# Attention scores in 32-row tiles with shared PSUM banks, on eight Trainium2 cores

## The chip, the cores and the metric

The kernel runs on the 8 NeuronCores of one Trainium2 chip. The time is the device time of the slowest core in microseconds. A core has TensorE (PE in the profile, its weight loads are PEld), VectorE (DVE), ScalarE (ACT), GpSimd (POOL) and SyncE (SP, which here only issues DMAs). Each has its own instruction queue, runs it in order, and waits at semaphores. TensorE writes to PSUM, which has eight banks of 512 float32 columns on 128 partitions.

## What is computed

Two residual blocks on x of shape (32, 128, 48, 48). The second one is the attention that the change touches: 8 heads of 16, 64 landmarks, 2304 tokens an image.

```python
x = x + L0_conv(_gn(x), ...)          # a dynamic convolution, not touched
x = x + L1_conv(_gn(x), ...)          # attention:
q, k, v = heads(seq @ w_qkv);  q = q * 16 ** -0.5
q_land, k_land = means of q and k over 36 tokens each      # 64 landmarks
attn1 = softmax(q @ k_land.T)         # 2304 x 64 a head
attn2 = softmax(q_land @ k_land.T)    # 64 x 64
attn3 = softmax(q_land @ k.T)         # 64 x 2304
out = attn1 @ pinv(attn2, 6 iterations) @ (attn3 @ v)
out = out + conv(v, res_kernel)       # 33 taps along the tokens
out = (heads joined) @ w_out + b_out
```

## The kernel before

Three phases follow each other, with a barrier between them. `phase_conv` does the convolution for all images on every core. `phase_pinv` iterates the pseudo-inverses. `phase_attention` does the attention of the core's own four images, b = 0 to 3, one after another. Each engine's order is written out by hand, and semaphores count the steps. For b = 0 to 2 "follows" is true: while an image is worked on, the next image's q, k, v, landmark maxima and residual convolution are made in between. The last image has none of that.

An image has two loops.

- **Score steps**, u = 0 to 8, two tiles of 128 tokens each. `scores3` (L1573) puts the shift (a matmul of ones with `land_shift`, L1582) and the products k x QBD (L1585) into two banks. The heads lie in two halves of 64 rows, so two tiles of the array work at once. Even steps use banks 0 and 1, odd steps 4 and 5. ScalarE takes the exponential (`exp3`, L1480). `token_max` (L1611) makes products in bf16, whose negated maxima VectorE writes to M1 (L1388). `values3` (L1595) multiplies the exponentials of the step before with V into bank 2. `token_shift` (L1631) transposes three tiles of M1 when they are there, in five of the nine steps. GpSimd adds up one tile of each step for the denominators (L1367), VectorE the other (L1447).
- **Chunks**, c = 0 to 5, of 384 tokens. `scores1` (L1644, L1647) works in two rounds g, each for half of the pairs of heads, both into banks 0 and 1, so the second round waits for the exponential of the first (`exp1`, L1488). `project` (L1706, L1704) makes k, v and q of the next image. `landmark_max` (L1716) makes four products, one a pair of heads, for VectorE's maxima (L1397). `values1` (L1678, L1680) makes numerator and denominator of chunk c-1 in banks 2 and 3, for the last chunk in 0 and 1. VectorE divides (`normalise`, L1413 and L1415) and adds the residual (L1418). `turn_residual` (L1688) and `project_out` (L1696) use banks 4 and 5, and VectorE's `finish` (L1424) adds the result to x.

In chunk 0 a chain runs from the sums (`sums3`, L1604) over 1/den (L1402), a transpose (L1656), the ScalarE copy `wbd` (L1533), `pinv_values` (L1666) and the copy `W2` (L1538). After the chunks come eight `residual` products (L1619, L1620) and `landmark_shift`.

All products of the next image and the token maxima take turns in two auxiliary banks, 6 and 7. The lists `own` and `nxt` give the order, and `aux` (L1274) makes entry n use bank n % 2. So each product waits until the engine that reads the one but last has finished.

On ScalarE a chunk's order is: exponential of round 0, two copies of k (L1513, L1514), copy of v (L1510), exponential of round 1, two copies of q.

Of the kernel before, what the change touches and what calls it, by code (L numbers as in the profile page):

```python
# [19 lines left out]
NH, DH = 8, 16  # L20
# [30 lines left out]
HALF = 64  # L51
M1_N = HALF + 4

# [24 lines left out]
def build(nc, x, tables, weights, skew, consts, out):  # L78

    with ExitStack() as whole:  # L80
# [36 lines left out]
        QBDb, land_shift = sb(whole, "QBDb", [128, NH, LM], BF16), sb(whole, "land_shift", [HALF + 1, 4 * LM], BF16)  # L117
# [6 lines left out]
        M1 = sb(whole, "M1", [128, NT, M1_N])  # L124
        QBD, KBD, KBDb = sb(whole, "QBD", [128, 4, LM]), sb(whole, "KBD", [128, 4, LM]), sb(whole, "KBDb", [128, NH, LM], BF16)
        IAb, ONb, hm4 = sb(whole, "IAb", [128, 4, LM], BF16), sb(whole, "ONb", [128, 128], BF16), sb(whole, "hm4", [128, 4])
# [5 lines left out]
def phase_conv(nc, g):  # L132
# [8 lines left out]
    with ExitStack() as ph:  # L141
# [367 lines left out]
        def _(act):  # L509
# [85 lines left out]
            def landmark_shift():  # L595

                for j in range(2):
                    bank, before = USE["m3t", j]
                    act.wait_ge(d_ready[bank], before + 1)
                    a.copy(land_shift[HALF * j:HALF * j + 1, :], PS[0:1, bank, 0:4 * LM]).then_inc(d_free[bank], 1)  # L600
# [317 lines left out]
def phase_pinv(nc, g):  # L918
# [8 lines left out]
    with ExitStack() as ph:  # L927
# [38 lines left out]
        def _(pool):  # L966
# [7 lines left out]
            for n in range(TICKS):  # L974
                j = n % SLOTS
                wait(q_here, count(n))
                p.tensor_scalar(flat(V[j]), flat(Q[j]), 3.25, 1.0, ALU.mult, ALU.mult).then_inc(v_here, 1)
                if n % 2 == 0:
                    attention_constants(p, K, n // 2, *(g[name] for name in ("hmask", "QL", "KL", "M1", "IAb", "ONb", "hm4", "QBD", "KBD", "KBDb")))
# [194 lines left out]
def attention_constants(p, K, step, hmask, QL, KL, M1, IAb, ONb, hm4, QBD, KBD, KBDb):  # L1174
# [6 lines left out]
    elif step in (3, 4):  # L1181
        rows = slice(HALF * (step - 3), HALF * (step - 3) + 4)
        p.tensor_copy(IAb[rows, :, :], K[rows, K_IA:K_IA + 256].rearrange("p (h m) -> p h m", h=4))
    elif step in (5, 6):
        g = step - 5
        p.tensor_copy(hm4[HALF * g:HALF * (g + 1), :], K[HALF * g:HALF * (g + 1), K_HM + 4 * g:K_HM + 4 * (g + 1)])
    elif step == 7:
        spread_heads(p, QBD, QL[:, 0:1, :], hm4[:])
    elif step == 8:
        spread_heads(p, KBDb, KL[:, 0:1, :], hmask)  # L1190
    elif step == 9:
        spread_heads(p, KBD, KL[:, 0:1, :], hm4[:])
# [13 lines left out]
def phase_attention(nc, g):  # L1206
# [13 lines left out]
    VH, M1, IAb, ONb, hm4 = (g[n] for n in ("VH", "M1", "IAb", "ONb", "hm4"))  # L1220
    with ExitStack() as ph:
# [11 lines left out]
        SUM3 = [idle[:, NH * LM * j:NH * LM * (j + 1)] for j in range(2)]  # L1233
# [16 lines left out]
        summed, sums_ready = [s(f"b_summed{j}") for j in range(2)], s("b_sums_ready")  # L1250
        pool_gate = s("b_pool_gate")
        NB = NT // 2
        SIMS = NB + NCH * 2
        S3 = 4 * LM
# [11 lines left out]
        for c in range(NCH):  # L1266
            nxt += [("k", c), ("v", c), ("m3", c * PAIRS), ("q", c)] + [("m3", c * PAIRS + p) for p in range(1, PAIRS)]
# [14 lines left out]
        def sim_first(u):  # L1282

            return 0 if u % 2 == 0 else 4

        def nd_banks(c):

            return (2, 3) if c < NCH - 1 else (0, 1)
# [21 lines left out]
        def _(pool):  # L1310
# [6 lines left out]
            def spread(dst, src, n, heads, rows):  # L1317

                shape = [rows.stop - rows.start, heads.stop - heads.start, LM]
                return p.tensor_tensor(dst, src[rows, n:n + 1, :].to_broadcast(shape),  # L1320
                                       hmask[rows, heads].unsqueeze(2).to_broadcast(shape), ALU.mult)

            def spread4(dst, src, n):

                shape = [128, 4, LM]
                return p.tensor_tensor(dst[:], src[:, n:n + 1, :].to_broadcast(shape), hm4[:].unsqueeze(2).to_broadcast(shape), ALU.mult)

# [7 lines left out]
            def next_landmarks(b):  # L1335

                n = b + 1
                wait(sim_ready, b * SIMS + NB)
                spread4(QBD, QL, n)
                p.drain()  # L1340
                spread(QBDb[:], QL, n, slice(0, NH), slice(0, 128)).then_inc(qbd_ready, 1)
                bank, before = aux(b, ("m1", NT - 1))
                wait(aux_ready[bank], before + 1)
                spread(KBDb[:], KL, n, slice(0, NH), slice(0, 128)).then_inc(kbdb_ready, 1)
# [6 lines left out]
                wait(sim_ready, b * SIMS + SIMS)  # L1351
                spread4(KBD, KL, n).then_inc(kbd_ready, 1)
# [4 lines left out]
            def add_tile(b, u):  # L1357
# [3 lines left out]
                wait(sim_done, b * SIMS + (u + 1))  # L1361
                tile = E3[:, 2 * (u % 2), :]
                if u == 0:
                    last = p.tensor_copy(SUM3[0], tile)
                else:
                    p.drain()
                    last = p.tensor_tensor(SUM3[0], SUM3[0], tile, ALU.add)  # L1367
                last.then_inc(summed[0], 1)
# [11 lines left out]
        def _(dve):  # L1380
            v = nc.vector

            def token_max(b, tt):
# [4 lines left out]
                v.tensor_reduce(bass.AP(groups.tensor, groups.offset, [list(groups.ap[0]), [HALF, 2], [1, 4]]),  # L1388
                                PS[:, AUX[bank], :].rearrange("p (g h m) -> p g h m", g=2, h=4), axis=AX.X, op=ALU.max,
                                negate=True).then_inc(aux_free[bank], 1)  # L1390

            def landmark_max(b, c):

                for p in range(PAIRS):
                    bank, before = aux(b, ("m3", c * PAIRS + p))
                    dve.wait_ge(aux_ready[bank], before + 1)
                    v.tensor_reduce(pm3[:, p, c:c + 1], PS[:, AUX[bank], 0:CW], axis=AX.X, op=ALU.max).then_inc(aux_free[bank], 1)  # L1397
# [467 lines left out]
```

## Time and profile before

| | us |
|---|---|
| median of three runs (lowest, highest) | 800.41 (799.66, 801.14) |
| the profiled execution | 801.07 |
| its span on the slowest core, core 3 | 799.3 |
| spans of the other cores | 787.5 to 798.0 |

| engine, core 3 | busy us | share of the span |
|---|---|---|
| TensorE | 698.0 | 87% |
| VectorE | 605.2 | 76% |
| ScalarE | 522.4 | 65% |
| GpSimd | 391.4 | 49% |

The attention begins at 462 us. The score steps of its images start at 462.08, 551.80, 637.10 and 722.41 us. A share over the span mixes the stages, so the attention is read by stages, and inside a stage in order of time. A number in the column of an engine is the time in which it worked. PEclk is the granted TensorE clock as a share of full speed.

### The profile page before, as it was taken

The numbers are of one execution on the slowest core, as the hardware profiler recorded it, in microseconds if no ns is written. First come the engines' busy times: TensorE is split into PE (matmuls) and PEld (weight loads), VectorE is DVE, ScalarE is ACT, GpSimd is POOL, SyncE is SP. The second block draws the span as 40 slices with busy tenths as digits, with TensorE's granted clock in tenths as the row PEclk, the third lists the DMA queues.
The fourth block names the chain that finished last, engine by engine and source line by source line (L and its number), as shares of the span: only waits on it lengthen the run. The fifth ranks groups of instructions, "written<-read, shape, count | busy, mean of one in ns | idle before, by whom it ended". The sixth has DMA issues, their size and how long they took to land. (4 is left out here: it accounts for less than half of the span.)

```text
span 799.3 us, 16686 instructions; the slowest of 8 cores (787.5 to 799.3 us)
## 1 busy us (share of the span) xinstructions
PE 698.0 (87%) x6190; PEld 376.8 (47%) x6190; DVE 605.2 (76%) x1199; ACT 522.4 (65%) x1159; POOL 391.4 (49%) x357
## 2 busy tenths in 40 slices
PE   0998888889898989867799899999999999999885
PEld 0444444444444444444488844445444544445431
DVE  2698888888888888766389957676858685786566
ACT  3599998999999999764489835543554365534320
POOL 3488888888888888645055325110531044103200
PEclk9999999999999999999999979999999999999887
DMA  8243332523333331000000000001000010001001
GB/s 267 98 173 116 109 114 98 165 113 121 120 119 120 120 119 61 1 1 2 0 1 1 2 1 1 1 1 60 2 1 1 18 44 1 1 1 60 2 1 59
DMA packets 7936, 45.86 MB, mean 57 GB/s; under 512 B 688, under 2 KB 2736, under 8 KB 3376
## 3 DMA queue, kind: packets, MB, share of 16 engines
q1 hardware_dynamic: 7856, 44.79, 15.8%
q8 instruction: 50, 0.82, 0.4%
q14 instruction: 30, 0.25, 0.1%
HBM read 40.07 MB, written 4.72 MB: 56 GB/s over the span
## 5 line engine op out<-in xcount | busy, mean ns | idle before, releaser
L714 PE MATMUL PS<-c_FP,c_Wd 128*64 128x288 f32 x768 | 108.0, 416 | 0.7 <-ACT c_FP L544 0.7
L349 DVE SCALAR_TENSOR_TENSOR X<-PS,c_bias_o,X 128x576 f32<-128x576 f32 x128 | 98.3, 802 | 1.8 <-PE PS L683 1.8
L1488 ACT ACTIVATE E<-PS 128x768 f32<-128x768 f32 x48 | 38.9, 811 | 74.9 <-PE PS L1647 74.9
L368 DVE TENSOR_REDUCE c_raw<-X 128x3 f32<-128x768 f32 x96 | 86.9, 929 | 0.2 <-issue 0.2
L254 POOL TENSOR_TENSOR c_hx<-X 128x1152 f32<-128x1152 f32 x32 | 84.2, 2632 | 3.8 <-DVE c_wcs L381 3.5
L701 PE MATMUL PS<-X,c_wcs 128*32 128x384 f32 (+1 forms) x768 | 78.4, 498 | 1.0 <-ACT c_FP L544 0.2
L261 POOL TENSOR_TENSOR c_sum<-X 128x1152 f32<-128x1152 f32 x31 | 71.0, 2290 | 4.9 <-issue 4.6
L1413 DVE RECIPROCAL rec<-PS 128x384 f32<-128x384 f32 x24 | 61.2, 2549 | 16.0 <-PE PS L1680 16.0
L1367 POOL TENSOR_TENSOR E<-E 128x512 f32<-128x512 f32 x32 | 45.4, 1419 | 55.1 <-ACT E L1480 55.1
L1480 ACT ACTIVATE E<-PS 128x1024 f32<-128x1024 f32 x36 | 36.9, 1024 | 52.4 <-DVE E L1447 24.1
L518 ACT ACTIVATE junk<-X 128x2304 bf16<-128x2304 f32 x32 | 68.8, 2149 | 2.1 <-DMA X<-in_x 1.3
L714 PEld LDWEIGHTS PS<-c_FP,c_Wd 128*64 128x64 f32 x768 | 52.0, 137 | 35.2 <-ACT c_FP L544 3.4
L1397 DVE TENSOR_REDUCE pm<-PS 128x1 f32<-128x384 f32 x72 | 38.2, 554 | 39.7 <-PE PS L1716 39.7
L529 ACT ACTIVATE junk<-X 128x2304 bf16<-128x2304 f32 x32 | 67.7, 2115 | 0.0
L544 ACT ACTIVATE c_FP<-PS,c_fb 128x384 f32<-128x384 f32 x96 | 53.9, 604 | 17.1 <-PE PS L701 17.0
L1388 DVE TENSOR_REDUCE M<-PS 128x8 f32<-128x512 f32 x72 | 46.3, 683 | 22.2 <-PE PS L1611 22.2
L267 POOL TENSOR_TENSOR c_sum<-c_sum 128x576 f32<-128x576 f32 x31 | 40.5, 1307 | 34.4 <-DVE c_wcs L381 34.1
L1200 POOL COPY VH<-X 32x384 f32<-32x384 f32 (+1 forms) x24 | 11.5, 478 | 92.3 <-ACT X L1510 90.8
L683 PE MATMUL PS<-c_Y,c_T 32*128 32x288 f32 x512 | 55.4, 446 | 1.3 <-DVE X L349 1.3
L570 ACT ACTIVATE c_ex<-PS,c_nmx 128x64 f32<-128x64 f32 x128 | 38.5, 313 | 21.3 <-DVE c_nmx L412 21.3
L1644 PE MATMUL PS<-X,KBD 64*128 64x384 f32 x192 | 45.7, 554 | 5.1 <-ACT E L1488 5.1
L1585 PE MATMUL PS<-QBD,X 64*128 64x256 f32 x288 | 42.8, 417 | 0.0
(203 smaller groups left out, 1595.7 us busy)
## 6 DMA issues: line engine op xcount, KB each, us to landing
X<-in_x SPq DMA_DIRECT2D x32, 1152.0 KB, 6.2
out<-X SPq DMA_DIRECT2D x3, 1152.0 KB, 4.2
out<-X SPq DMA_DIRECT2D x1, 768.0 KB, 3.3
c_T<-in_tables SPq DMA_DIRECT2D x1, 609.5 KB, 10.9
TM<-in_skew SPq DMA_DIRECT2D x1, 512.0 KB, 8.5
TNP<-in_skew SPq DMA_DIRECT2D x1, 384.0 KB, 10.2
out<-X SPq DMA_DIRECT2D x1, 384.0 KB, 2.3
K<-in_consts SPq DMA_DIRECT2D x1, 377.0 KB, 8.7
```

The source lines that it names most:

```text
L254: p.tensor_tensor(hx[:], X[:, u % XRING, 0:N // 2], X[:, u % XRING, N // 2:N], ALU.add).then_inc(x_half, 1)
L261: p.tensor_tensor(sum1[:], seg[:, :, 0:SEG // 2], seg[:, :, SEG // 2:SEG], ALU.add)
L349: v.scalar_tensor_tensor(out_rows(X1[:, b % MINE, :], half, par), PS[:, O_BANK + par:O_BANK + par + 3:2, 0:YCOLS].rearrange("p h (i w) -> ...
L368: v.tensor_reduce(raw2[:, n % 2, KK * k:KK * (k + 1)], part, axis=AX.XY, op=ALU.max)
L518: a.activation(junk[:, int(u == 1)], src, ACT.Square, scale=N ** -0.5, accum_out=st[:, u % 2, 2:3])
L529: a.activation(junk[:, 1], src, ACT.Square, scale=N ** -0.5, accum_out=st[:, b % 2, 3:4]).then_inc(x1_squared, 1)
L544: a.activation(FP[:, per * c:per * (c + 1), 1:WW + 1], PS[:, f_bank(c), F_COLS[c]].rearrange("p (i w) -> p i w", w=WW), ACT.Relu, bias=fb[ ...
L683: last = mm(PS[:, O_BANK + q, 0:YCOLS], wfz[rows, q, :], Y[rows, b % 2, YCOLS * half:YCOLS * (half + 1)], start=True, stop=True)
L701: last = mm(dst[:, WW * (first - per * c):WW * (last_ - per * c)], wcs[:, m % 2, :], rows[:, r0:r0 + 2 * (last_ - first) - 1:2, :], start= ...
L714: last = mm(PS[64 * h:64 * (h + 1), Y_BANK + half, Y_COLS], Wd[:, m % 2, 64 * dx:64 * (dx + 1)], FP[:, i0:i0 + 2 * per - 1:2, dx:dx + WW], ...
L1388: v.tensor_reduce(bass.AP(groups.tensor, groups.offset, [list(groups.ap[0]), [HALF, 2], [1, 4]]), PS[:, AUX[bank], :].rearrange("p (g h m) ...
L1413: v.reciprocal(rec[:], PS[:, den, 0:CW])
```

## The change

Scores are now made for four pairs of heads at once, each pair in its own 32 rows of the array and its own bank, 0 to 3. Each score step uses all four banks, so `scores3` of a step waits for the exponential of the step before. `scores1` has one round a chunk in place of two. Numerator and denominator move to banks 4 and 5, which the score steps use for the values and sums of attn3. VectorE's half of the sums becomes four matmuls with ones a step in `values3`. M1 is bf16 and is turned by a matmul with a bf16 identity. In the chunks of an image that another follows, later work borrows the score banks once the exponentials have read them: the transposed residual and the output projection banks 0 and 1, the third and fourth landmark product banks 2 and 3. `values1` of a chunk runs at its end in place of in the middle of the next one, and ScalarE takes the second exponential before the copy of v. The last image has a loop of its own.

```diff
-HALF = 64
-M1_N = HALF + 4
+ROWS = 32
+M1_N = 3 * ROWS + 2
-        M1 = sb(whole, "M1", [128, NT, M1_N])
-        QBD, KBD, KBDb = sb(whole, "QBD", [128, 4, LM]), sb(whole, "KBD", [128, 4, LM]), sb(whole, "KBDb", [128, NH, LM], BF16)
+        M1 = sb(whole, "M1", [128, NT, M1_N], BF16)
+        QBD, KBD, KBDb = sb(whole, "QBD", [128, 2, LM]), sb(whole, "KBD", [128, 2, LM]), sb(whole, "KBDb", [128, NH, LM], BF16)
...
-            nxt += [("k", c), ("v", c), ("m3", c * PAIRS), ("q", c)] + [("m3", c * PAIRS + p) for p in range(1, PAIRS)]
+            nxt += [("k", c), ("v", c), ("m3", c * PAIRS), ("q", c), ("m3", c * PAIRS + 1)]
```

VectorE's new chunk loop:

```diff
+            def chunks(b):
+                for c in range(NCH):
+                    if c >= 1:
+                        add_residual(b, c - 1, True)
+                    landmark_max(b, c, (0, 1))
+                    if c >= 1:
+                        finish(b, c - 1, True)
+                    landmark_max(b, c, (2, 3))
+                    normalise(b, c)
...
```

ScalarE's order and the new constant:

```diff
                 for c in range(NCH):
-                    for g in range(2):
-                        exp1(b, c, g)
-                        if follows and g == 0:
-                            project(b, "k", c)
-                            project(b, "v", c)
+                    exp1(b, c, 0)
+                    if follows:
+                        project(b, "k", c)
+                    exp1(b, c, 1)
+                    if follows:
+                        project(b, "v", c)
...
+            for p in range(PAIRS):
+                last = a.copy(IAb[ROWS * p:ROWS * p + 2, :, :], K[0:2, K_IA:K_IA + 2 * LM].rearrange("p (h m) -> p h m", h=2))
```

TensorE: the score steps, the sums at the end of `values3`, `scores1` and the two chunk loops:

```diff
             def scores3(b, u):
-                if u >= 2:
-                    pe.wait_ge(sim_done, b * SIMS + (u - 1))
+                if u >= 1:
+                    pe.wait_ge(sim_done, b * DONE + u)
...
-                    for j, rows in enumerate(row_half):
-                        last = mm(PS[:, first + j, S3 * t:S3 * (t + 1)], kT[rows, 128 * (2 * u + t):128 * (2 * u + t + 1)],
+                    for p, rows in enumerate(pair_rows):
+                        last = mm(PS[:, p, S3 * t:S3 * (t + 1)], kT[rows, 128 * (2 * u + t):128 * (2 * u + t + 1)],
...
+                for p, rows in enumerate(pair_rows):
+                    last = mm(PS[rows, SUM_BANK, 0:128], K[:, K_ON:K_ON + 32], E3[:, 2 * (u % 2) + 1, 128 * p:128 * (p + 1)],
+                              start=(u == 0), stop=False)
...
+            def scores1(b, c, follows):
...
+                pe.wait_ge(sim_done, b * DONE + NB + 2 * c)
+                if c == 1:
+                    pe.wait_ge(w2_ready, b + 1)
+                if c >= 1 and follows:
+                    for j in range(2):
+                        pe.wait_ge(pair_free[j], b * NCH + c)
+                if c >= 2 and follows:
+                    pe.wait_ge(fin, b * NCH + (c - 1))
...
+            def chunks(b):
+                for c in range(NCH):
+                    scores1(b, c, True)
+                    if c == 0:
+                        token_shift(b, NCH - 1)
+                        sums3(b)
+                    pe.wait_ge(xn_ready, b * NCH + (c + 1))
+                    project(b, "k", c)
+                    project(b, "v", c)
+                    if c == 0:
+                        turn_wt(b)
+                    else:
+                        turn_residual(b, c - 1, True)
+                    landmark_max(b, c, 0)
+                    project(b, "q", c)
+                    if c >= 1:
+                        project_out(b, c - 1, True)
+                    landmark_max(b, c, 1)
+                    if c == 0:
+                        pinv_values(b)
+                    landmark_max(b, c, 2)
+                    landmark_max(b, c, 3)
+                    values1(b, c)
+                for h in range(2):
+                    residual(b, h)
+                turn_residual(b, NCH - 1, True)
...
+            def last_chunks(b):
+                for c in range(NCH):
+                    scores1(b, c, False)
+                    if c == 0:
+                        token_shift(b, NCH - 1)
+                        sums3(b)
+                        turn_wt(b)
+                        pinv_values(b)
+                    if c >= 1:
+                        values1(b, c - 1)
+                        turn_residual(b, c - 1, False)
+                    if c >= 2:
+                        project_out(b, c - 2, False)
...
```

## Rows read from the trace of the kernel before

**Rows 1.** Busy time by stretch: start:end, length, busy us per engine, PEclk, DMA.
```profile
551.80:577.78 25.98, 24.95 (x268) 12.72 (x267) 20.75 (x27) 14.81 (x20) 10.85 (x9) 1.00 0.12 47
577.78:637.10 59.32, 57.41 (x358) 28.91 (x354) 40.04 (x53) 26.93 (x55) 11.33 (x18) 1.00 0.00 1
748.39:796.53 48.14, 36.72 (x238) 13.64 (x234) 28.51 (x29) 10.53 (x15) 1.34 (x1) 0.84 0.04 17
753.50:763.80 10.30, 9.26 (x49) 3.78 (x51) 1.31 (x1) 1.89 (x3) 0.00 (x0) 0.50 0.01 2
```
**Rows 2.** Timeline of TensorE, two score steps: start us, length, engine, line, operation.
```profile
559.29 0.39 PE L1582 MATMUL PS<-land_shift,ONb 1*128 1x512 bf16 x2
...
562.37 0.39 PE L1582 MATMUL PS<-land_shift,ONb 1*128 1x512 bf16 x2
562.69 1.13 PE L1585 MATMUL PS<-QBD,X 64*128 64x256 f32 x8
563.75 0.60 PE L1611 MATMUL PS<-KBDb,junk 128*128 128x512 bf16 x2
564.29 0.64 PE L1595 MATMUL PS<-E,X 128*32 128x128 f32 x16
564.87 0.39 PE L1582 MATMUL PS<-land_shift,ONb 1*128 1x512 bf16 x2
```
**Rows 3.** Timeline of ScalarE, one exponential of a score step.
```profile
560.79 1.02 ACT L1480 ACTIVATE E<-PS 128x1024 f32<-128x1024 f32 x1 [0.65 <-PE PS L1585]
```
**Rows 4.** Line 683 of the conv stage: count, least/median/most ns, first and last start.
```profile
L683 PE MATMUL PS<-c_Y,c_T x512: 398/401/505, 31.4 to 345.0; 32*128 32x288 f32 x171
```
**Rows 5.** Timeline of TensorE, one chunk.
```profile
600.22 0.92 PE L1644 MATMUL PS<-X,KBD 64*128 64x384 f32 x4
...
602.84 0.92 PE L1644 MATMUL PS<-X,KBD 64*128 64x384 f32 x4
...
603.96 0.34 PE L1716 MATMUL PS<-junk,QBDb 128*128 128x384 bf16 x1
604.13 0.81 PE L1706 MATMUL PS<-X,W 128*128 128x384 f32 x2
604.87 0.85 PE L1678 MATMUL PS<-E,W 128*32 128x384 f32 x8
...
606.30 0.34 PE L1716 MATMUL PS<-junk,QBDb 128*128 128x384 bf16 x1
606.47 0.49 PE L1688 MATMUL PS<-K,X 128*128 128x128 f32 x3
...
607.45 0.49 PE L1716 MATMUL PS<-junk,QBDb 128*128 128x384 bf16 x2
607.87 0.59 PE L1644 MATMUL PS<-X,KBD 64*128 64x384 f32 x2
```
**Rows 6.** Timeline of ScalarE, the same chunk.
```profile
601.45 0.81 ACT L1488 ACTIVATE E<-PS 128x768 f32<-128x768 f32 x1 [3.24 <-PE PS L1647]
602.28 0.49 ACT L1513 ACTIVATE X<-PS 128x384 f32<-128x384 f32 x1
...
603.04 0.48 ACT L1510 COPY X<-PS 128x384 f32<-128x384 f32 x1
```
**Rows 7.** Timeline of VectorE, the same chunk.
```profile
601.11 2.55 DVE L1413 RECIPROCAL rec<-PS 128x384 f32<-128x384 f32 x1
603.73 0.56 DVE L1415 TENSOR_TENSOR Y<-PS,rec 128x384 f32<-128x384 f32 x1
...
604.85 0.61 DVE L1424 SCALAR_TENSOR_TENSOR X<-PS,W,X 128x384 f32<-128x384 f32 x1
605.38 0.55 DVE L1397 TENSOR_REDUCE pm<-PS 128x1 f32<-128x384 f32 x1
```
**Rows 8.** Timeline of VectorE, two reciprocals of the last image; four more repeat them.
```profile
773.97 2.56 DVE L1413 RECIPROCAL rec<-PS 128x384 f32<-128x384 f32 x1 [1.39 <-PE PS L1680]
...
779.72 2.56 DVE L1413 RECIPROCAL rec<-PS 128x384 f32<-128x384 f32 x1 [1.39 <-PE PS L1680]
```

More of the change, by code:

```diff
@@ L599, in landmark_shift @@
                     act.wait_ge(d_ready[bank], before + 1)
-                    a.copy(land_shift[HALF * j:HALF * j + 1, :], PS[0:1, bank, 0:4 * LM]).then_inc(d_free[bank], 1)
+                    for p in range(2):
+                        row = ROWS * (2 * j + p)
+                        last = a.copy(land_shift[row:row + 1, :], PS[0:1, bank, 128 * p:128 * (p + 1)])
+                    last.then_inc(d_free[bank], 1)
             def last_rounds(t):
@@ L978, in _ @@
                 if n % 2 == 0:
-                    attention_constants(p, K, n // 2, *(g[name] for name in ("hmask", "QL", "KL", "M1", "IAb", "ONb", "hm4", "QBD", "KBD", "KBDb")))
+                    attention_constants(p, K, n // 2, *(g[name] for name in ("hmask", "QL", "KL", "M1", "ONb", "IDb", "QBD", "KBD", "KBDb")))
         @block.vector
@@ L1171, in spread_heads, with attention_constants @@
     return p.tensor_tensor(dst[:], src.to_broadcast(shape), mask.unsqueeze(2).to_broadcast(shape), ALU.mult)
-def attention_constants(p, K, step, hmask, QL, KL, M1, IAb, ONb, hm4, QBD, KBD, KBDb):
+def attention_constants(p, K, step, hmask, QL, KL, M1, ONb, IDb, QBD, KBD, KBDb):
     p.drain()
@@ L1180, in attention_constants @@
         p.memset(ONb[:], 1.0)
[L1181 to L1189, printed above, removed]
+    elif step == 3:
+        p.tensor_copy(IDb[:], K[:, K_ID:K_ID + 128])
+    elif step == 4:
+        spread_heads(p, QBD, QL[:, 0:1, :], K[:, K_DM:K_DM + 2])
+    elif step == 5:
         spread_heads(p, KBDb, KL[:, 0:1, :], hmask)
-    elif step == 9:
-        spread_heads(p, KBD, KL[:, 0:1, :], hm4[:])
+    elif step == 6:
+        spread_heads(p, KBD, KL[:, 0:1, :], K[:, K_DM:K_DM + 2])
     p.drain()
@@ L1630, in token_shift @@
                 for j in range(TPC):
[L1631 removed]
+                    last = mm(PS[0:M1_N, AUX[bank], 128 * j:128 * (j + 1)], M1[:, TPC * c + j, :], IDb[:], start=True, stop=True)
                 last.then_inc(aux_ready[bank], 1)
[L1634 to L1648 removed]
@@ new lines, in scores1 @@
+            def scores1(b, c, follows):
+                bank, before = aux(b, ("m1t", c))
+                pe.wait_ge(aux_free[bank], before + 1)
+                pe.wait_ge(sim_done, b * DONE + NB + 2 * c)
+                if c == 0:
+                    if b > 0:
+                        pe.wait_ge(kbd_ready, b)
+                    else:
+                        pe.wait_ge(ia_ready, 1)
+                if c == 1:
[5 more added lines that the diff above has]
+                    pe.wait_ge(fin, b * NCH + (c - 1))
+                cols = slice(CW * c, CW * (c + 1))
+                for p, rows in enumerate(pair_rows):
+                    mm(PS[:, p, 0:CW], KBD[rows].rearrange("p h m -> p (h m)"), qT[rows, cols], start=True, stop=False)
+                for p in range(PAIRS):
+                    rows = slice(ROWS * p, ROWS * p + 2)
+                    last = mm(PS[:, p, 0:CW], IAb[rows].rearrange("p h m -> p (h m)"), tok_shift[rows, cols], start=False, stop=True)
```

282 lines of the change are left out of this document (119 added, 163 removed).

## The prediction

> **What bounds the kernel now.** I read the busy times by stage first [rows 1]. They cover image 1's steps (9 score steps), its chunks with their tail (6 chunks, then the residual matmuls), the last image's chunks, and a stretch of those at low clock. In the first two TensorE is busy 24.95 of 25.98 us and 57.41 of 59.32 us at granted clock 1.00, the upper of its two levels (2.4 GHz). No other engine comes near, so TensorE is the bound there. In the last image's chunks it has 36.72 of 48.14 us at 0.84. That stage is a chain of waits. For 10.30 us of it the clock is 0.50, the lower level (1.2 GHz).
>
> Then I read TensorE in order of time. A score step takes 2.50 us (562.37 to 564.87), or 3.08 us where a token-shift transpose is due (559.29 to 562.37) [rows 2]. A chunk takes 7.65 us (600.22 to 607.87), with no wait longer than the pipeline's own gaps [rows 5]. The last image repeats every 5.75 us (773.97 to 779.72) [rows 8].
>
> **The score steps, part by part.** Now a step's scores take 1.38 us (562.37 to 563.75): 0.32 for the two 512-column ones-matmuls and 1.06 for the four products, each two passes, two tiles at a time [rows 2]. After the change four 32-row tiles run side by side, each over half the columns. Halving the column time (0.21 of 0.32, 0.86 of 1.06) and keeping the rest (weight load, switch) gives 0.21 + 0.63 = 0.84; with weight loads that may show I take 0.87. That removes 0.51 us. The bound above is nothing removed (tiles one pair after another); below, half of 1.38 removed. The conv stage has such a row: 32 x 128 tiles, four to an output half, with median 401 ns for 288 columns [rows 4]. That is near enough to take concurrency as given.
>
> Added per step: four ones-matmuls for the sums. The value products now in that place take 0.57 us (564.29 to 564.87) for four passes of four tiles [rows 2], so two more passes cost about 0.22 us. The turn of M1 goes from three f32 transposes to three bf16 matmuls: 0.58 (3.08 less 2.50) becomes about 0.43, with bounds of 0.3 and 0.58. VectorE loses its tile addition, and sums3 half its matmuls.
>
> TensorE's step is then 2.50 - 0.51 + 0.22 = 2.2 us, or 2.6 us with a turn.
>
> The four banks are no longer doubled: scores3 of step u waits for the exponential of u-1. That closes a loop: scores 0.87, the last matmul's pipeline about 0.1, exponential 1.02 [rows 3], signals 0.1. It makes 2.1 us, 0.1 under TensorE's own step, so I cost the wait at nothing except in step 0, where no values stand beside it (2.1). If the exponential slips by more than 0.1 us, each step grows by the excess. Behind this wait stand the token maxima, values and turns, and for the maxima VectorE. Nine steps: 2.1 + 3 x 2.2 + 4 x 2.6 + 3.4 for the last, whose own values follow its turn = 22.5, against 25.98. That saves 3.4 us an image, or 13.7 for four; image 0 takes the same, its clock stretch staying.
>
> **The chunks of images 0 to 2.** One score round replaces two: 1.12 us (602.84 to 603.96) goes, so TensorE's own work falls to 6.5 us. But the order around it changes. I walk one chunk from the start of its scores, with durations from [rows 5 to 7] and 0.05 for a signal:
> - TensorE: scores to 1.12; k and v to 2.62, where the second round starts now; turn of the residual to about 2.95; first landmark product to 3.1.
> - ScalarE: exponential of pairs 0 and 1 at 1.23 to 2.04; k copies 0.76 to 2.82; exponential of pairs 2 and 3 to 3.6; v copy 0.48, to 4.05. Until now v was copied before the second exponential.
> - TensorE: q needs the auxiliary bank that v leaves, so it waits from 3.1 to 4.1. Queued behind it: q 0.74 to 4.84, output projection 0.65 (two thirds of the 0.98 that turn and projection take together) to 5.5, second landmark product, whose result comes 0.34 later, 5.87.
> - VectorE: second landmark maximum, finish, third and fourth maximum, about 0.5 each after overlap, to 7.9.
> - The next scores need the banks of pairs 2 and 3, which that last maximum frees: 7.9.
>
> They wait for two things more that cost nothing: `fin` of chunk c-2, which VectorE signals before that maximum, and the exponentials, done at 3.6. Behind the wait stand k and v, and so all that ScalarE does for the next chunk. The values of this chunk end at 7.4 and cover nothing of the rest. VectorE's reciprocal and multiplication, 2.55 + 0.56, and the residual addition 0.56 run while the next chunk's scores, k and v go on: ready at about 3.7, before the 4.84 at which the projection needs them. So a chunk takes 7.9 us in place of 7.65, although TensorE has 1.1 us less to do. The bounds are 6.5 (no wait binds) and 8.5 (each signal 0.1 later).
>
> Chunk 0 has its values inside now, plus the chain sums, 1/den, transpose, wbd, pinv, W2 in TensorE's order: walked the same way, 8.4. Then 4 x 7.9, and 7.4 up to chunk 5's values. The tail keeps eight residuals, one turn and projection and the shift, some 9.3 us of matmul, with the third residual waiting for the ScalarE copy that waits for the turn, and land_shift now four copies: 10.5. Sum: 8.4 + 31.6 + 7.4 + 10.5 = 57.9, against 59.32. It saves 1.4 us, 4.2 for three images.
>
> After packing, the bound here is whoever empties PSUM [rows 6, 7]. The Trainium skill says so as a rule (TensorEngine Tiling (Array Packing), PSUM Bottleneck): once TensorE is sped up by tiles, the copy out can take over. By TensorE alone the chunk would be 6.5 us.
>
> **The last image.** Its period of 5.75 is scores, exponential, scores, values, turn, projection in series. With one round, TensorE's 3.8 us fall below a loop that was hidden: reciprocal 2.56, multiplication ending 3.2 after its start, then values 1.43 into the same two banks and 0.15 of signals: 4.8 us. Five periods save 4.7. The start (scores of both rounds, pinv, low clock) gains about 1.1. In sum 5.8 saved. The last chunk no longer has banks of its own, which the 4.8 contains.
>
> **Smaller edits.** The store queue and GpSimd's order stay. Constants: fewer GpSimd steps, in gaps of the iteration; nothing. M1 in bf16, QBD and KBD halved: off the path. Four copies of IAb on ScalarE before the first exponential: at most 1 us, hidden by the barrier and the first scores; 0.5 if not.
>
> **Sum.** 13.7 + 4.2 + 5.8 = 23.7 us off the profiled execution's 801.07, which is 777.4. That execution lies 0.66 above the median of the three runs, 800.41, so I forecast 776.7.
>
> **The rivals.**
> 1. TensorE stays the bound in the chunks (6.5 us): 15 steady chunks less 1.4 is 21 us more, 756. For it: everything else has slack in sum. Against it: q and v share a bank by the alternation of `aux`. 5%.
> 2. The clock falls in chunk 0, which now holds waits for 1/den, v and W2 without the second round between. It fell in just that chain of the last image and stayed at 0.50 for 10.30 us [rows 1]. It costs half of that less the 1.1 of slack, about 4 us an image: 789. 20%.
> 3. Tiles overlap incompletely. The columns (0.54 of a step, some 0.8 of a chunk's 1.12) take a third longer than forecast: 36 x 0.18 + 15 x 0.27 = 10 us back, 787. 10%. The Trainium skill has such a measurement (TensorE: Matmul & The Clock Gate, Measured speedup vs the span model): 3.07 times for four row tiles. The row of the conv stage speaks for full overlap [rows 4].
> 4. Slower: the waits of the chunk loop (about 1.4 of 7.9 us) bring the clock down there. At the low level its 6.5 us of work become some 12.4, a chunk 4.5 us longer. The time is above 800.41 once 6 of 18 chunks are hit; at 8 it is 813. Against it: outside the low stretch TensorE is busy only 27.5 of 37.8 us of the last image's chunks, and the mean clock of 0.84 leaves no more than 5 us at the lower level there [rows 1]. 7%.
> 5. The change doesn't do what it says: tiles run two at a time. Scores save nothing: 36 x 0.5 and, with chunks at 9.0, 15 x 1.1 = 35 us are given back, 811. 3%.
>
> **How the numbers follow.** The forecast has 52%, within 768 to 783. Cases 1, 2 and 3 (35%) are faster too. 3% is for no change, since gains might be eaten by waits on both sides. Under 0.2%, 1.6 us, this kernel can't be told from no change. The range that leaves out the far ends of 1, 4 and 5 and holds 2 and 3 is 765 to 792. Faster 0.87, same 0.03, slower 0.10.
>
> **What would show it.** In the changed profile: score steps at 2.2 and 2.6 us; q waiting about 1 us for ScalarE's v copy; scores1 waiting for VectorE's last landmark maximum; chunks at 7.9; the last image's reciprocals 4.8 us apart; granted clock 1.00 through images 1 and 2. I am wrong if a chunk's wait has another releaser or TensorE shows no waits, if steps stay at 2.5, or if the clock row drops in the chunks.

## The result and the profile after

The changed kernel takes 767.19 us (median of four runs, 766.79 to 767.95) against 800.03 for the kernel before: ratio 0.9589, 95% interval 0.9572 to 0.9605. The forecast was 776.7. Some executions, of the kernel before and of three kernels below (e2_max1_last, e4_sums_on_vector, e12_one_row_tile), run longer at a lower clock on one half of the cores or more; the ratios leave them out. The profiled execution took 767.95 us with a span of 766.1, where the one before had 801.07 and 799.3.

Busy time by stretch, changed kernel (columns as in [rows 1]): score steps of image 0, score steps of image 1, its chunks with the tail, the last image's chunks; then the first stretch at the lower clock level (1.2 GHz) in the first and in the last of these.

```profile
462.51:485.67 23.16, 22.14 (x429) 13.73 (x429) 11.60 (x18) 16.25 (x24) 10.88 (x10) 0.85 0.01 2
544.02:564.21 20.19, 19.57 (x431) 12.43 (x430) 11.60 (x18) 15.47 (x21) 10.51 (x9) 1.00 0.01 2
564.21:622.55 58.34, 50.64 (x350) 27.38 (x347) 38.43 (x52) 26.18 (x56) 9.25 (x18) 1.00 0.05 21
721.27:763.36 42.09, 27.71 (x230) 11.40 (x226) 26.82 (x27) 9.98 (x15) 0.25 (x1) 0.89 0.05 19
...
463.90:470.70 6.80, 5.89 (x72) 3.33 (x76) 2.76 (x5) 3.44 (x5) 1.88 (x2) 0.50 0.01 2
726.70:730.10 3.40, 3.33 (x24) 1.27 (x28) 0.00 (x0) 1.31 (x2) 0.00 (x0) 0.50 0.02 5
```

The same view of the kernel before for image 0, which stands in no group ahead:

```profile
462.08:492.49 30.41, 29.46 (x268) 14.26 (x268) 20.46 (x26) 15.15 (x20) 10.70 (x10) 0.83 0.01 1
464.00:474.20 10.20, 10.20 (x63) 4.40 (x61) 5.41 (x8) 4.08 (x6) 3.14 (x3) 0.53 0.00 0
```

Against [rows 1], image 1's score steps went from 25.98 to 20.19 us, its chunks with the tail from 59.32 to 58.34, the last image from 48.14 to 42.09. Image 0's steps went from 30.41 to 23.16, more than the others, since the low stretch there is 6.80 us long in place of 10.20. In the chunks the clock stays at 1.00. The attention starts 0.43 us later (462.51, before 462.08). The same stages of the other images repeat image 1's within 0.02 us, so the sum is 7.25 + 3 x 5.79 + 3 x 0.98 + 6.05 - 0.43 = 33.2 us, the difference of the spans.

TensorE in order of time through a score step with the tail of a turn ahead of it (changed kernel; columns as in [rows 2]):

```profile
552.21 0.37 PE L1632 MATMUL PS<-IDb,M 128*98 128x128 bf16 x3
552.52 0.29 PE L1580 MATMUL PS<-land_shift,ONb 1*128 1x256 bf16 x4
552.63 0.62 PE L1583 MATMUL PS<-QBD,X 32*128 32x128 f32 x16
553.19 0.60 PE L1612 MATMUL PS<-KBDb,junk 128*128 128x512 bf16 x2
553.72 0.65 PE L1595 MATMUL PS<-E,X 128*32 128x128 f32 x16
554.18 0.40 PE L1598 MATMUL PS<-E,K 128*32 128x128 f32 x8
554.52 0.29 PE L1580 MATMUL PS<-land_shift,ONb 1*128 1x256 bf16 x4
```

Read from start to start: scores 0.67 us (552.52 to 553.19), maxima 0.53, values and sums 0.80, together 2.00; the turn takes 0.3, by which its step is 2.30 long. The scores had taken 1.38 [rows 2].

The chunks: TensorE, ScalarE and VectorE in order of time, changed kernel, with what ended the idle time in brackets. The last TensorE row and the last three VectorE rows are from the last image.

```profile
588.29 0.93 PE L1654 MATMUL PS<-X,KBD 32*128 32x384 f32 x8 [0.55 <-DVE pm L1387]
...
592.26 0.91 PE L1716 MATMUL PS<-X,W 128*128 128x384 f32 x2 [0.66 <-ACT X L1501]
...
596.29 0.60 PE L1654 MATMUL PS<-X,KBD 32*128 32x384 f32 x4 [0.55 <-DVE pm L1387]
...
739.16 0.85 PE L1686 MATMUL PS<-E,W 128*32 128x384 f32 x8 [1.25 <-DVE Y L1404]
```
```profile
591.02 0.82 ACT L1479 ACTIVATE E<-PS 128x768 f32<-128x768 f32 x1
591.71 0.50 ACT L1501 COPY X<-PS 128x384 f32<-128x384 f32 x1
```
```profile
594.02 0.56 DVE L1384 TENSOR_REDUCE pm<-PS 128x1 f32<-128x384 f32 x1 [1.74 <-PE PS L1728]
594.49 0.61 DVE L1416 SCALAR_TENSOR_TENSOR X<-PS,W,X 128x384 f32<-128x384 f32 x1
595.02 1.01 DVE L1387 TENSOR_REDUCE pm<-PS 128x1 f32<-128x384 f32 x2
...
735.82 2.56 DVE L1402 RECIPROCAL rec<-PS 128x384 f32<-128x384 f32 x1 [1.05 <-PE PS L1688]
738.46 0.56 DVE L1404 TENSOR_TENSOR Y<-PS,rec 128x384 f32<-128x384 f32 x1
...
756.57 2.56 DVE L1402 RECIPROCAL rec<-PS 128x384 f32<-128x384 f32 x1 [1.71 <-PE PS L1688]
```

A chunk takes 8.00 us (588.29 to 596.29). q waits 0.66 us for ScalarE's v copy, which stands behind the second exponential; the scores wait 0.55 us for VectorE's last landmark maximum, which stands behind `finish`. In the last image the values wait for the multiplication after the reciprocal; its reciprocals are 4.89 us apart, except for the last, which follows after 6.07 us (750.50 to 756.57): the values ahead of it run at the lower clock level (granted clock 0.50 from 754.0 to 757.4).

### The profile page after: what moved, and what is told of

It is laid out like the page before. It is cut to its first block and busy times, and to the rows that moved or that the text cites. A ratio compares the mean times of both kernels' runs of the same rounds, so it can differ in the third digit from the quotient of the medians.

```text
span 766.1 us, 17847 instructions; the slowest of 8 cores (759.9 to 766.1 us)
## 1 busy us (share of the span) xinstructions
PE 646.5 (84%) x6806; PEld 369.3 (48%) x6806; DVE 562.4 (73%) x1163; ACT 522.3 (68%) x1171; POOL 381.5 (50%) x354
## 5 line engine op out<-in xcount | busy, mean ns | idle before, releaser
L1374 DVE TENSOR_REDUCE M<-PS 128x8 bf16<-128x512 f32 x72 | 46.4, 686 | 47.7 <-PE PS L1612 47.7
L1353 POOL TENSOR_TENSOR E<-E 128x512 f32<-128x512 f32 x32 | 40.6, 1268 | 33.3 <-ACT E L1471 33.3
L1716 PE MATMUL PS<-X,W 128*128 128x384 f32 x72 | 32.9, 538 | 11.3 <-ACT X L1501 11.3
L1384 DVE TENSOR_REDUCE pm<-PS 128x1 f32<-128x384 f32 x36 | 19.9, 553 | 29.3 <-PE PS L1728 29.3
L980 POOL TENSOR_SCALAR V<-Q 128x512 f32<-128x512 f32 x24 | 20.1, 837 | 42.5 <-DVE Q L1041 22.7
```

Of the source, the lines that this page charges most:

```text
L1716: last = mm(PS[:, AUX[bank], 0:CW], wq if what == "q" else wk, XN[:, cols], start=True, stop=True)
```

## The experiments

Each kernel was timed in three rounds beside the kernel before; the ratio is to that one. The stages are those of image 1 in the profile: score steps, then chunks with tail. Where no base is named, it is the changed kernel.

| kernel | us | ratio, 95% interval | steps | chunks |
|---|---|---|---|---|
| changed | 767.19 | 0.9589 (0.9572 to 0.9605) | 20.19 | 58.34 |
| e1_v_before_exp | 756.78 | 0.9464 (0.9425 to 0.9503) | 20.18 | 54.50 |
| e2_max1_last | 763.19 | 0.9534 (0.9508 to 0.9559) | 20.18 | 55.85 |
| e3_both_orders | 751.22 | 0.9391 (0.9364 to 0.9418) | 20.19 | 52.69 |
| e4_sums_on_vector | 782.07 | 0.9765 (0.9739 to 0.9790) | 22.83 | 59.29 |
| e5_no_tile_sums | 762.42 | 0.9525 (0.9499 to 0.9550) | 19.19 | 58.33 |
| e6_turn_f32 | 773.28 | 0.9644 (0.9591 to 0.9698) | 21.01 | 58.51 |
| e7_same_tile_twice | 771.59 | 0.9644 (0.9619 to 0.9669) | 21.27 | 58.52 |
| e8_ones_last | 770.94 | 0.9639 (0.9621 to 0.9658) | 21.04 | 58.36 |
| e9_vector_for_gpsimd | 773.42 | 0.9654 (0.9618 to 0.9689) | 20.45 | 58.60 |
| e10_last_copies | 746.08 | 0.9327 (0.9305 to 0.9349) | 20.18 | 52.70 |
| e11_turn_first | 747.39 | 0.9337 (0.9296 to 0.9379) | 20.19 | 51.99 |
| e12_one_row_tile | 917.78 | 1.1490 (1.1467 to 1.1513) | 61.44 | 58.49 |

**The two waits of a chunk.** ScalarE's order:

```diff
                     project(b, "k", c)
+                    project(b, "v", c)
                 exp1(b, c, 1)
-                if follows:
-                    project(b, "v", c)
```

> ScalarE copies v before the second exponential of a chunk, as it did before the change; nothing else moves. In the changed kernel q waits 0.66 us for that copy and the next scores 0.55 us for VectorE's last landmark maximum. My theory: q's wait is a link of the chain that sets the chunk, so it goes in full: chunk 8.00 becomes 7.35 us, q shows no wait, the scores' wait stays near 0.55; 15 steady chunks x 0.66 and some 0.5 for each chunk 0 make 11 us, time 756. Rival: VectorE's own order (reciprocal, multiplication, addition, maxima) sets the chunk; the wait moves from q to the projection or to the second maximum and the chunk stays at 7.9 to 8.0, time 766.

A chunk takes 7.29 us (581.73 to 589.02). q starts without a wait; the scores' wait stays. TensorE, same view as above:

```profile
581.73 0.93 PE L1653 MATMUL PS<-X,KBD 32*128 32x384 f32 x8 [0.55 <-DVE pm L1387]
...
585.00 0.91 PE L1715 MATMUL PS<-X,W 128*128 128x384 f32 x2
...
589.02 0.93 PE L1653 MATMUL PS<-X,KBD 32*128 32x384 f32 x8 [0.55 <-DVE pm L1387]
```

VectorE's order:

```diff
-                landmark_max(b, c, (0, 1))
+                landmark_max(b, c, (0,))
                 if c >= 1:
                     finish(b, c - 1, True)
-                landmark_max(b, c, (2, 3))
+                landmark_max(b, c, (2, 3, 1))
```

> VectorE takes the second landmark maximum, which lies in an auxiliary bank, after finish and the maxima of pairs 2 and 3, whose banks the next scores need. My theory: finish begins when the projection lands, about 0.7 us earlier, so the banks are free before TensorE is done and the scores' wait of 0.55 us goes: chunk 7.45 us, q's wait stays 0.66; 17 chunks x 0.55 make 9 us, time 758. Rival: the maxima are bound by when their products come, so the order on VectorE changes nothing: chunk 8.0, time 767; or k's next auxiliary bank now comes late and the chunk is 8.1 or more.

A chunk takes 7.37 us: the scores' wait is gone, q's 0.66 stays.

```profile
584.39 0.93 PE L1654 MATMUL PS<-X,KBD 32*128 32x384 f32 x8
...
588.37 0.91 PE L1716 MATMUL PS<-X,W 128*128 128x384 f32 x2 [0.66 <-ACT X L1501]
...
591.77 0.60 PE L1654 MATMUL PS<-X,KBD 32*128 32x384 f32 x4
```

The stage is 2.49 us shorter, 7.5 in three images and not the 9 expected: chunk 0 and the stretch from chunk 5 on gain nothing. The profiled execution took 761.29, 6.7 less than the changed kernel's, with a last image 1.0 us longer, which the edit doesn't touch; the median of 763.19 fell by 4 only. What took the rest is not shown.

Both edits together:

> Both reorderings. My theory: both waits go and TensorE's own work sets the chunk: 8.00 - 0.66 - 0.55 = 6.8 us, 18 x 1.2 = 21 us, time 746. Rival one: VectorE, whose work is 6.26 us of a chunk, becomes the bound through reciprocal to projection: chunk 7.1 to 7.3, time 753. Rival two: without waits the granted clock falls below 1.00 in the chunks, which then show TensorE rows longer by the same share; chunk 7.0 and up although no wait is left.

Both waits go and nothing regular takes their place: 6.79 us a chunk, but for one of 7.14 in image 1. The time fell by 16 us where 21 were expected, since chunk 0 and the stretch from chunk 5 on gain only 0.6 us each. Its stage of image 1 (windows view), TensorE now busy 50.80 of 52.69 us at clock 1.00:

```profile
558.08:610.77 52.69, 50.80 (x350) 26.70 (x347) 38.47 (x52) 26.41 (x56) 9.24 (x18) 1.00 0.06 24
```

So the two waits are two links of one chain, each worth its own length, and beneath them TensorE is the bound.

**The sums on TensorE.** Undone, with VectorE's tile addition as before the change:

```diff
...
                     token_max(b, 2 * u + 1)
+                    if u:
+                        add_tile(b, u - 1)
+                add_tile(b, NB - 1)
...
-                for p, rows in enumerate(pair_rows):
-                    last = mm(PS[rows, SUM_BANK, 0:128], K[:, K_ON:K_ON + 32], E3[:, 2 * (u % 2) + 1, 128 * p:128 * (p + 1)],
-                              start=(u == 0), stop=False)
...
```

> The sums part undone: VectorE adds its half of the tiles again and TensorE's four ones-matmuls a step go. TensorE's step falls from 2.00 to 1.67 us (1.97 with a turn), VectorE's rises from 1.29 to 1.98, the loop of scores and exponential stands at some 1.95. My theory: the step stays at 2.0 us for another reason, the steps with a turn fall from 2.30 to 2.05, and the time is 763 to 767, so that this part of the change brought nothing. Rival: the sums on TensorE are needed because VectorE's 1.98 us are a series with waits between: step 2.2 to 2.3, time 775.

Both expectations were too low: 782. Five of image 1's nine steps take 2.2 or 3.0 us, since the exponential of a step waits for both additions of two steps before. VectorE and GpSimd in order of time:

```profile
552.68 0.69 DVE L1441 TENSOR_TENSOR E<-E 128x512 f32<-128x512 f32 x1
...
555.08 1.50 DVE L1441 TENSOR_TENSOR E<-E 128x512 f32<-128x512 f32 x1
```
```profile
552.78 1.74 POOL L1353 TENSOR_TENSOR E<-E 128x512 f32<-128x512 f32 x1 [1.66 <-ACT E L1486]
554.76 1.27 POOL L1353 TENSOR_TENSOR E<-E 128x512 f32<-128x512 f32 x1 [0.24 <-ACT E L1486]
```

The addition that starts first takes its usual 0.69 or 1.27 us, and the other one waits for it: GpSimd's from 554.76 ends at 556.03, VectorE's from 555.08 at 556.58, 0.14 us before the 556.72 that it would take if it had begun when the other ended. The Trainium skill has a rule on this (SBUF — State Buffer, Who interferes with whom): a VectorE instruction with two SBUF inputs contends with a GpSimd instruction that reads SBUF, over a port pair that is held as an exclusive lock. The rows agree to within 0.14 us. To tell this from a series on VectorE that is too long by itself, GpSimd's additions were given to VectorE:

```diff
...
             def image(b, follows):
 
-                for u in range(NB):
-                    add_tile(b, u)
                 if follows:
                     next_landmarks(b)
...
                     token_max(b, 2 * u + 1)
+                    if u:
+                        add_tile(b, u - 1)
+                add_tile(b, NB - 1)
```

> GpSimd adds no tiles; VectorE adds the half that GpSimd had, TensorE keeps its own half. With VectorE and GpSimd each adding a half the step rose to 2.2 and 2.97 us, and where their additions ran at the same time VectorE's took 1.50 us in place of 0.69 and GpSimd's 1.74 in place of 1.27. Theory one, it is these two disturbing each other: with VectorE alone every addition takes 0.69, VectorE has 1.98 us of work a step and the steps are 2.0 to 2.1 and 2.3, time 766 to 772. Theory two, VectorE's series of two maxima, drain and addition is too long by itself: steps 2.2 to 3.0 as there, time 778 or more.

Steps of 2.00 to 2.08 and 2.30 to 2.42, every addition of VectorE 0.69, behind the same two maxima as before: it is the two engines that disturb each other. The stage is 0.26 us longer than in the changed kernel; the whole time came out 1.4 above the upper end of the forecast.

```profile
554.47 0.69 DVE L1426 TENSOR_TENSOR E<-E 128x512 f32<-128x512 f32 x1
```

**The loop beneath the score step.** The four ones-matmuls of a step were left out:

```diff
-                for p, rows in enumerate(pair_rows):
-                    last = mm(PS[rows, SUM_BANK, 0:128], K[:, K_ON:K_ON + 32], E3[:, 2 * (u % 2) + 1, 128 * p:128 * (p + 1)],
-                              start=(u == 0), stop=False)
...
```

> Leaves out the sums of every second tile (TensorE's four ones-matmuls a step), so the denominators lack them; the sum of the other tiles by GpSimd stays. TensorE's step falls from 2.00 to 1.67 us, 1.97 with a turn; the loop of scores (0.67 and their end), exponential (1.02) and signals stays. Theory one, the loop was as long as TensorE's step: plain steps stay at 1.9 to 2.0 us, those with a turn become 1.97, 5 x 0.3 less an image, time 760. Theory two, TensorE alone set the step: 1.67 and 1.97 us, 9 x 0.33 less an image, time 755.

Plain steps take 1.89 us, steps with a turn 2.21. So the loop stands at 1.89, only 0.11 under TensorE's 2.00, and the step could give no more than that. Steps with a turn stayed above the 1.97 that both theories gave: the turn starts 0.14 us after VectorE's first maximum ends (543.10 to 543.24), and the next scores stand behind it.

**Where the scores' time went.** Three edits of `scores3`. The ones-matmuls behind the products:

```diff
-                for p in range(PAIRS):
-                    row = slice(ROWS * p, ROWS * p + 1)
-                    mm(PS[:, p, 0:2 * S3], ONb[row, :], land_shift[row, :].unsqueeze(1).to_broadcast([1, 2, S3]), start=True, stop=False)
...
+                for p in range(PAIRS):
+                    row = slice(ROWS * p, ROWS * p + 1)
+                    last = mm(PS[:, p, 0:2 * S3], ONb[row, :], land_shift[row, :].unsqueeze(1).to_broadcast([1, 2, S3]), start=False, stop=True)
```

> In each step's scores the four ones-matmuls follow the products in place of going ahead of them; the same sums. My forecast had 0.87 us for the scores, 0.67 were measured. Theory one: the f32 weights of the first product load beside the ones-matmuls, so the load that I had left standing does not show; with the products first it shows again, 0.1 to 0.2 us a step, 36 steps make 4 to 7 us, time 771 to 774. Theory two: the load hides just as well beside whatever runs ahead (sums or turn), and the time that I had left standing was column time all along: step 2.00, time 767.

Each step is 0.10 us longer:

```profile
551.14 0.73 PE L1580 MATMUL PS<-QBD,X 32*128 32x128 f32 x16
551.69 0.29 PE L1584 MATMUL PS<-land_shift,ONb 1*128 1x256 bf16 x4
551.91 0.60 PE L1612 MATMUL PS<-KBDb,junk 128*128 128x512 bf16 x2
```

Where it goes shows if the row of the 16 passes is cut short and the weight loads (PEld) are set beside it. The changed kernel (TensorE's view ends at 552.77), then this one (it ends at 551.35):

```profile
552.63 0.40 PE L1583 MATMUL PS<-QBD,X 32*128 32x128 f32 x8
552.52 0.54 PEld L1583 LDWEIGHTS PS<-QBD,X 32*128 32x128 f32 x16
```
```profile
551.14 0.39 PE L1580 MATMUL PS<-QBD,X 32*128 32x128 f32 x4
551.14 0.54 PEld L1580 LDWEIGHTS PS<-QBD,X 32*128 32x128 f32 x16 [0.20 <-ACT E L1471]
```

In the changed kernel the first load starts 0.11 us ahead of the first pass, beside the ones, and 0.14 us after that pass eight have started. Here load and first pass start together, and 0.21 us later only four passes have started. So part of the time that the forecast left standing is hidden by the order, as theory one has it.

The products pair by pair:

```diff
-                for t in range(2):
-                    for p, rows in enumerate(pair_rows):
+                for p, rows in enumerate(pair_rows):
+                    for t in range(2):
```

> The eight score products of a step are issued pair by pair (both token tiles of one pair, then the next pair), in place of four pairs in turn; the same matmuls, the same results. Two in a row then use the same 32 rows. Theory one, tiles overlap only with neighbours in the order of issue: of 16 passes of about 0.11 us only those where the pair changes overlap, 13 are left in a row, so the products take 1.43 us in place of 0.44 and a step 3.0 in place of 2.0; 36 steps x 1.0 make 803. Theory two, TensorE queues for each row tile apart, so the order is indifferent: step 2.0, time 767.

A step grows by 0.12 us, the products' part from 0.56 to 0.67, again at its start: by 554.30, 0.18 us after the first pass, five have started.

```profile
554.12 0.74 PE L1583 MATMUL PS<-QBD,X 32*128 32x128 f32 x16
554.79 0.60 PE L1612 MATMUL PS<-KBDb,junk 128*128 128x512 bf16 x2
```

Theory one falls. Theory two had still to be told from overlap on one and the same tile, so all went to pair 0's rows:

```diff
-                    row = slice(ROWS * p, ROWS * p + 1)
+                    row = slice(0, 1)
...
-                        last = mm(PS[:, p, S3 * t:S3 * (t + 1)], kT[rows, 128 * (2 * u + t):128 * (2 * u + t + 1)],
-                                  QBD[rows].rearrange("p h m -> p (h m)"), start=False, stop=(t == 1))
+                        last = mm(PS[:, p, S3 * t:S3 * (t + 1)], kT[0:ROWS, 128 * (2 * u + t):128 * (2 * u + t + 1)],
+                                  QBD[0:ROWS].rearrange("p h m -> p (h m)"), start=False, stop=(t == 1))
```

> In every score step all four ones-matmuls and all eight products take their rows from pair 0, so that they share one row tile; number, shape and target banks stay. (Pairs 1 to 3 so get the scores of pair 0.) With four row tiles the 16 passes of the products start in fours 0.11 us apart, and with both products of a pair in a row the step grew by 0.12 us only. Theory one, passes on one row tile follow one another and those on different tiles run side by side, whatever the order of issue: 16 x 0.11 = 1.8 us in place of 0.44 for the products and 4 x 0.11 in place of 0.12 for the ones, a step 3.7 us in place of 2.0, 36 x 1.7 = 61 us, time 828. Theory two, 32-row matmuls overlap whatever their tile, and the order is indifferent for that reason: step 2.0 to 2.2, time 767 to 774.

TensorE in a step at the upper clock level (2.4 GHz, image 1's first) and in the next, and the stage as a whole:

```profile
577.28 1.95 PE L1583 MATMUL PS<-QBD,X 32*128 32x128 f32 x16
579.15 0.60 PE L1612 MATMUL PS<-KBDb,junk 128*128 128x512 bf16 x2
...
581.16 3.62 PE L1583 MATMUL PS<-QBD,X 32*128 32x128 f32 x16
```
```profile
576.83:638.27 61.44, 60.86 (x430) 45.56 (x430) 11.59 (x18) 15.56 (x21) 12.14 (x12) 0.53 0.00 1
```

On one row tile the products take 1.87 us (577.28 to 579.15), as theory one has it, against 0.56 on four: 3.3 times. What no theory had is the clock: 0.53 on the mean of the stage, although TensorE is busy for 60.86 of 61.44 us. That is why a step takes 6.78 us and not the 3.7 expected, and the whole 918 and not 828.

**The turn.** M1 in f32 and transposes again:

```diff
-        M1 = sb(whole, "M1", [128, NT, M1_N], BF16)
+        M1 = sb(whole, "M1", [128, NT, M1_N])
...
-                    last = mm(PS[0:M1_N, AUX[bank], 128 * j:128 * (j + 1)], M1[:, TPC * c + j, :], IDb[:], start=True, stop=True)
+                    last = nc.tensor.transpose(PS[0:M1_N, AUX[bank], 128 * j:128 * (j + 1)], M1[:, TPC * c + j, :], ident)
```

> The turn of the token shifts undone: M1 in f32 again and three f32 transposes in place of three bf16 matmuls, all else as changed. The bf16 turn was measured at 0.30 us in a step, where my forecast took 0.43. Theory one, the change of type made the whole difference: the f32 turn takes 0.58 us as it did before the change, 4 steps an image become 2.58 and each of the 6 turns costs 0.28 more, 24 x 0.28 = 6.7 us, time 774. Theory two, part of the old 0.58 was a switch between tiles of other sizes that the new order saves too: f32 turn at 0.45, 24 x 0.15 = 3.6 us, time 771.

Theory two in the step: one with a turn takes 2.46 us, the f32 turn 0.47 (553.66 to 554.13) and not 0.58. The whole time rose by 6.1 us where 3.6 were expected; in its profile the attention starts 2.6 us later, which the edit doesn't reach.

```profile
553.66 0.54 PE L1632 MATMUL PS<-K,M 128*98 128x128 f32 x3
554.13 0.29 PE L1580 MATMUL PS<-land_shift,ONb 1*128 1x256 bf16 x4
```

**The last image, and a faster version.** On top of both reorderings, ScalarE copies numerator and denominator out of their banks:

```diff
+            def copy_nd(b, c):
+                cols = slice(CW * c, CW * (c + 1))
+                act.wait_ge(nd_ready, b * NCH + (c + 1))
+                a.copy(kT[:, cols], PS[:, DEN_BANK, 0:CW])
+                a.copy(XN[:, cols], PS[:, NUM_BANK, 0:CW]).then_inc(nd_free, 1)
...
```

> The kernel with both reorderings (751.2 us), and in the last image's chunks 0 to 4 ScalarE copies numerator and denominator out of their two banks as soon as they are there, two copies of 0.5 us, and VectorE works from the copies. My theory: the period of 4.89 us is reciprocal 2.56, multiplication to 3.2, values 1.43 into the same banks and signals; with the copies the banks are free 1.1 us after the values in place of 3.2, and VectorE's own work sets the period, 2.56 + 0.56 + 0.56 + 0.61 with gaps, 4.3: 4 to 5 periods save 0.6 each, time 749. Rival: the banks don't matter, the chain through residual turn, addition and projection holds 4.9, and the copies only add 1.1 us once, time 752.

746.08 us, the fastest of all that were run, 21 us under the changed kernel. The period falls from 4.89 to between 4.26 and 4.74, the first to 3.74 (VectorE, last image):

```profile
721.25 2.55 DVE L1407 RECIPROCAL rec<-X 128x384 f32<-128x384 f32 x1 [0.41 <-ACT X L1529]
725.51 2.54 DVE L1407 RECIPROCAL rec<-X 128x384 f32<-128x384 f32 x1
730.03 2.55 DVE L1407 RECIPROCAL rec<-X 128x384 f32<-128x384 f32 x1 [0.19 <-ACT X L1529]
```

The gain of 5.1 us over e3_both_orders is more than the five periods give (21.5 us in place of 5 x 4.89, so 2.9). Of the 4.7 us between the two profiles 1.4 lie ahead of the attention, where the two kernels don't differ, and 3.4 in the last image, where e3_both_orders has a first period of 6.18.

```diff
+                turn_residual(b, NCH - 1, True)
                 for h in range(2):
                     residual(b, h)
-                turn_residual(b, NCH - 1, True)
```

> The kernel with both reorderings and the last image's copies (746.1 us), and in the tail of an image's chunks the last residual turn stands ahead of the eight residual matmuls in place of behind the second. The third residual waited 0.54 us for ScalarE's copy of the first, which waits for that turn, and VectorE's last addition for it too. Theory one, that wait goes and nothing takes its place: tail 0.5 us shorter in three images, time 744.5. Theory two, VectorE's multiplication before the addition ends late anyway, the projection then waits for it in TensorE's order and the tail stays: 746.

In image 1 the stage is 0.71 us shorter, as theory one has it. The whole time, 747.39, can't be told from 746.08; its intervals overlap, and the attention started 2.3 us later in this profile, which the edit doesn't reach.

## Why the prediction was right and where it was wrong

The direction, the range and the two waits of the chunks held; the forecast was 9.5 us too high. In the last image a sum came out right by luck. Point by point:

- **Score steps: the step that failed.** The forecast kept "the rest (weight load, switch)" of the scores in full and came to 0.87 us a step and 22.5 us an image. The scores took 0.67. Nine steps x 0.20 and four turns x 0.13 are the 2.3 us by which 20.19 lies below 22.5, and over four images 9.2 us. The lower bound named there (half of 1.38 removed, 0.69) was the value, but not because everything halved: the columns did by design, and of the rest, some 0.3 us, about 0.1 is left. Of the 0.20, 0.10 is the first weight load, which now runs beside the ones-matmuls (e8_ones_last). The other 0.10 is in the ones themselves, which take 0.11 us up to the products (552.52 to 552.63), forecast 0.21; why was not tried.
- **The turn.** Forecast 0.43, measured 0.30, at the lower bound. The type saves 0.16 (e6_turn_f32); 0.12 of the old 0.58 went without it. In the trace of before the turn starts 0.14 us after VectorE's first maximum ends (561.80 to 561.95), which empties the bank that the turn writes; now the sums' matmuls stand in that gap, and without them it is there again (e5_no_tile_sums). No run tried it by itself. The 3.08 was not the whole price either: three of image 1's five turns waited longer for a maximum, as the last section shows, 0.6 us in all.
- **Image 0.** The forecast left its clock stretch as it was; it shrank from 10.20 to 6.80 us and gave 1.5 us more. Why it shrank is not shown.
- **The sums.** +0.22 us on TensorE as forecast (0.80 for values and sums, 0.58 before). What they avoid was not in the forecast, which had VectorE's lost addition at nothing: with that addition back in their place the kernel takes 782.
- **The exponential's loop.** Forecast 2.1, just under TensorE's 2.2; measured 1.89 under 2.00. The order was right, both sizes too large.
- **Chunks.** Forecast 7.9, measured 8.00, with both waits where they were put; e1 to e3 show each. Chunk 0 took 8.08 (8.4 forecast), the tail 10.9 (10.5), the whole 58.34 (57.9).
- **Last image.** The loop is there, 4.89 us (4.8), and e10_last_copies shows it. But that 6.05 us were saved (5.8) is luck. The forecast took five periods of 5.75 before; the trace has four of 5.73 to 5.76 and a last of 4.28 (785.48 to 789.76), since the last chunk had banks of its own. After, the last period is 6.07, at the lower clock. So the five periods together saved 1.6 us and not 4.7. The stretch from the stage's start to the first reciprocal went from 14.1 to 9.7 us, 4.4 saved and not 1.1, while the low stretch in it shrank from 10.30 to 3.40.
- **The rivals.** Rival 1 needs the two waits gone; then TensorE is the bound, at 6.79 us and not at 6.5. Rivals 2 and 4 did not come: clock 1.00 through the chunks of images 0 to 2. Rivals 3 and 5 did not come either: four tiles do 3.3 times what one does (e12_one_row_tile). The Trainium skill's 3.07 (TensorE: Matmul & The Clock Gate, Measured speedup vs the span model), named beside rival 3, is near that; but the kernel before had two tiles already, and from two to four the products went from 1.06 to 0.56 us, nearly the full factor, the hidden weight load included.

## What to carry to other kernels

When a matmul is packed into more tiles, ask of each fixed part of the measured stretch whether it stays: here 0.2 of some 0.3 us went, half of that because a weight load found other matmuls to run beside. After packing, look for the two or three links by which other engines hand banks back: here two lines of order, with no work added, gave another 16 us. And move elementwise work away from an engine that shares its SBUF access with another, even onto the busiest one: here a few short matmuls cost 4.8 us (e5_no_tile_sums) and avoid 14.9 (e4_sums_on_vector).

## What the runs showed of the hardware that I had not expected

- A stage in which TensorE was busy for 60.86 of 61.44 us ran at a mean granted clock of 0.53, when its score matmuls all lay on one 32-row tile; on four tiles the same number of matmuls ran at 1.00. A TensorE that is hardly ever idle is no guard against the lower level.
- The order in which matmuls on four 32-row tiles are issued hardly matters: pair by pair costs 0.12 us a step, where passes that start in order would have cost 1.0. On one tile a pass takes 0.117 us (1.87 by 16), so pair by pair in strict order 13 of them in a row would take 1.5 us, and 0.67 were measured. The Trainium skill (TensorE: Matmul & The Clock Gate, The mechanism) has matmuls start and end strictly in order of issue; here the measurement differs, and decides.
- VectorE's and GpSimd's additions exclude each other for nearly whole instructions: 1.50 us for 0.69, and 1.74 for 1.27. In the kernel before this was at work in the score steps as well. Mostly it lay under TensorE's 2.50 us, but three of image 1's five turns had to wait, 0.21 to 0.39 us, for a maximum that stood behind such an addition. Kernel before, VectorE and TensorE:

```profile
565.56 1.51 DVE L1447 TENSOR_TENSOR E<-E 128x512 f32<-128x512 f32 x1
567.00 1.27 DVE L1388 TENSOR_REDUCE M<-PS 128x8 f32<-128x512 f32 x2
```
```profile
567.82 0.49 PE L1631 MATMUL PS<-K,M 128*68 128x128 f32 x3 [0.39 <-DVE M L1388]
```
